# Probabilities times values in three 256-column matmuls into one sum, in place of a 512-column and a 256-column one into two

### Which function is being tuned?

```python
q = (x @ Wq).reshape(h, n, d); k = (x @ Wk).reshape(h, n, d); v = (x @ Wv).reshape(h, n, d)
a = jnp.einsum('hnd,hmd->hnm', q, k) * d ** (-0.5)
a = a + adj + adj
mask = adj == 0.0
a = jnp.where(mask, -1000000.0, a)
a = jax.nn.softmax(a, axis=-1)
a = jnp.where(mask, 0.0, a)
out = jnp.einsum('hnm,hmd->hnd', a, v)
out = out.transpose(1, 0, 2).reshape(n, h * d)
x = layernorm(x + out @ Wout)
```

### What was edited?

The two matmuls of a block become three of 256 columns, all into the first half of the bank, with the high part of the probabilities as weights in the first two. With one sum in place of two, one VectorE instruction adds a tile instead of two, and the semaphore between the two is gone.

```diff
-        summed, rden_ready, pv_done, half_added, added = (
-            sem("summed"), sem("rden_ready"), sem("pv_done"), sem("half_added"), sem("added"))
+        summed, rden_ready, pv_done, added = (
+            sem("summed"), sem("rden_ready"), sem("pv_done"), sem("added"))
...
                     rows = min(P, N - t * P)
-                    for half, done in enumerate((half_added, added)):
-                        if half == 1:
-                            dve.wait_ge(half_added, h * TILES + t + 1)
-                        nc.vector.scalar_tensor_tensor(
-                            out=acc[0:rows, t, :], in0=pv[b][0:rows, half * D:(half + 1) * D],
-                            scalar=rden[0:rows, b:b + 1], in1=acc[0:rows, t, :], op0=ALU.mult, op1=ALU.add
-                        ).then_inc(done, 1)
+                    nc.vector.scalar_tensor_tensor(
+                        out=acc[0:rows, t, :], in0=pv[b][0:rows, 0:D], scalar=rden[0:rows, b:b + 1],
+                        in1=acc[0:rows, t, :], op0=ALU.mult, op1=ALU.add).then_inc(added, 1)
...
                         hi, lo = (pt[:, k * P:k * P + rows] for pt in pt2[b])
 
-                        nc.tensor.matmul(pv[b][0:rows, :], hi, v2[:, k, :, :].rearrange("p i n -> p (i n)"),
-                                         start=k == 0, stop=False)
-                        last = nc.tensor.matmul(pv[b][0:rows, 0:D], lo, v2[:, k, 0, :],
-                                                start=False, stop=k == TILES - 1)
+                        for n, (part, i) in enumerate(((hi, 0), (hi, 1), (lo, 0))):
+                            last = nc.tensor.matmul(pv[b][0:rows, 0:D], part, v2[:, k, i, :],
+                                                    start=k == 0 and n == 0, stop=k == TILES - 1 and n == 2)
                     last.then_inc(pv_done, 1)
```

### Where does the old version spend its time?

How to read it: one execution, slowest core, us unless ns; L and a number is a source line. 1 busy time by engine, 2 the same in 40 slices (tenths; PEclk the granted TensorE clock), 3 DMA queues, 4 the chain that set the end, 5 groups by cost and what they waited for, 6 DMA issues and landing times.

```text
span 1022.9 us, 15153 instructions
## 1 busy us (share of the span) xinstructions
PE 1008.8 (99%) x5902; PEld 901.1 (88%) x5902; DVE 551.5 (54%) x881; ACT 386.9 (38%) x455; POOL 162.5 (16%) x207
## 2 busy tenths in 40 slices
PE   7999999999999999999999999999999999999997
PEld 6999999988888888888888888888888898889886
DVE  5300001699875557555665566556655665566556
ACT  4333334433353335333533343334333443344332
POOL 0000000422221121112111211121112111211110
PEclk9999999999999999999999999999999999999999
DMA  8534476780130013001300120012001200100001
GB/s 295 222 154 208 181 308 248 294 268 6 55 119 0 0 55 119 0 0 54 114 5 0 54 103 15 0 54 91 27 0 54 82 37 0 54 0 0 0 0 54
DMA packets 16881, 85.21 MB, mean 83 GB/s; under 512 B 1286, under 2 KB 6042, under 8 KB 14052
## 3 DMA queue, kind: packets, MB, share of 16 engines
q1 hardware_dynamic: 16868, 85.05, 22.3%
HBM read 50.38 MB, written 34.66 MB: 83 GB/s over the span
## 4 chain that ended last, share of the span: by engine, by line
PE 97%; DVE 1%; DMA 1%; issue 0%; ACT 0%; SPq 0%; POOL 0%; POOLq 0%
PE ps L649 32%; PE ps L667 21%; PE ps L635 18%; PE ps L669 11%; PE ps L657 10%; PE ps L692 6%; DMA land<-in_wk 1%; DVE acc L550 0%; DVE acc L533 0%; ACT pt_hi L403 0%; DVE wk_lo L466 0%; ACT wk_hi L359 0%; DVE stats L539 0%; SPq L225 0%; POOL acc L290 0%
## 5 line engine op out<-in xcount | busy, mean ns | idle before, releaser
L667 PE MATMUL ps<-v,pt_hi 128*128 128x512 f32 (+1 forms) x968 | 346.6, 399 | 0.0
L403 ACT ACTIVATE pt_hi<-ps 128x1408 fp32r<-128x1408 f32 x88 | 118.5, 1347 | 406.7 <-PE ps L657 406.7
L669 PE MATMUL ps<-v,pt_lo 128*128 128x256 f32 (+1 forms) x968 | 270.6, 280 | 0.0
L509 DVE CUSTOM_DVE_ANT_0 prob<-ps,edge,floor 128x1354 f32<-128x1354 f32 x88 | 143.0, 1625 | 159.6 <-issue 159.6
L667 PEld LDWEIGHTS ps<-v,pt_hi 128*128 128x128 f32 (+1 forms) x968 | 177.5, 183 | 41.0
L649 PE MATMUL ps<-k_lo,q_hi 128*128 128x512 f32 x528 | 194.6, 369 | 0.0
L649 PE MATMUL ps<-k_hi,q_hi 128*128 128x512 f32 x528 | 194.3, 368 | 0.0
L649 PE MATMUL ps<-k_hi,q_lo 128*128 128x512 f32 x528 | 193.9, 367 | 0.0
L516 DVE TENSOR_TENSOR pt_lo<-ps,pt_hi 128x1408 fp32r<-128x1408 f32 x88 | 142.9, 1624 | 74.6 <-ACT pt_hi L403 74.6
L669 PEld LDWEIGHTS ps<-v,pt_lo 128*128 128x128 f32 (+1 forms) x968 | 179.0, 185 | 0.0
L317 POOL TENSOR_TENSOR q_hi<-qraw,zeros 128x256 fp32r<-128x256 f32 x88 | 70.7, 804 | 632.8 <-PE ps L649 632.8
(11 more groups left out here) (73 smaller groups left out, 1004.9 us busy)
## 6 DMA issues: line engine op xcount, KB each, us to landing
kraw<-k_spill SPq DMA_DIRECT2D x8, 1354.0 KB, 6.1
qraw<-q_spill SPq DMA_DIRECT2D x8, 1354.0 KB, 6.0
vraw<-v_spill SPq DMA_DIRECT2D x8, 1354.0 KB, 6.0
k_spill<-out_buf SPq DMA_DIRECT2D x4, 1804.0 KB, 5.7
v_spill<-out_buf SPq DMA_DIRECT2D x4, 1804.0 KB, 5.7
q_spill<-out_buf SPq DMA_DIRECT2D x4, 1804.0 KB, 5.7
edge<-in_adj SPq DMA_DIRECT2D x10, 677.0 KB, 10.6
k_spill<-out_buf SPq DMA_DIRECT2D x2, 1808.0 KB, 9.2
```

The source lines that it names most:

```text
L403: nc.scalar.activation(pt2[b][0][:, :], ptp, ACT.Copy).then_inc(pt_hi, 1)
L509: nc.vector.tensor_tensor_reduce(out=prob[b][:, 0:N], in0=score, in1=edge[t][:, :], scale=2.0, scalar=floor[:, t:t + 1], op0=ALU.add, op1= ...
L667: nc.tensor.matmul(pv[b][0:rows, :], hi, v2[:, k, :, :].rearrange("p i n -> p (i n)"), start=k == 0, stop=False)
L669: last = nc.tensor.matmul(pv[b][0:rows, 0:D], lo, v2[:, k, 0, :], start=False, stop=k == TILES - 1)
```

### How fast was the old version?

| | before |
|---|---|
| median of 3 runs | 1025.05 us (1024.67 to 1026.03) |
| span of the profiled execution | 1022.9 us |
| mean granted TensorE clock | 0.998 |
| TensorE matmul busy | 1008.8 us (99%), 5902 instructions |
| VectorE busy | 551.5 us (54%), 881 instructions |
| ScalarE busy | 386.9 us (38%) |
| GpSimd busy | 162.5 us (16%) |
| chain that ended last, by engine | PE 97%, DVE 1%, DMA 1% |

### What did the forecast say?

TensorE was taken to bound the kernel. 1025.05 us less 4 for the groups' pace and 0.7 at the end gave about 1020.5 us, 8 in 10 between 1014 and 1027.

### Faster or slower?

Slower: a run takes 0.95% more time than it did.

| | before | after |
|---|---|---|
| median | 1025.07 us (1024.67 to 1026.03, 4 runs) | 1035.4 us (1033.78 to 1035.56, 4 runs) |
| ratio | | 1.0095, 95% interval 1.0082 to 1.0109 |
| span of the profiled execution | 1022.9 us | 1033.5 us |
| mean granted TensorE clock | 0.998 | 0.998 |
| TensorE matmuls | 5902 | 6870 |

The account below looks back on a forecast made before the run.

Parts of the forecast that it names:

- That TensorE bounds the kernel, and only its pace and the end count: Whole kernel: TensorE matmuls busy 99% of the span, waiting 7.4 us, so only its group pace and VectorE's final work matter.
- That the pace of the new form can be read off another line of the same kernel: Probabilities-times-values groups: line 692's 114 ns matmuls give 342 ns for three, taking 3 to 5 us off over 968 groups.
- The 0.345 us from which the prediction started: Probabilities-times-values groups before: distance of the starts from 599.98 to 604.12, with 0.35 to 0.353 in busier stretches.
- The way in which it could end slower: Same groups: 118 ns matmuls beside other engines' traffic plus a third weight load, 354 ns or more, about 1030 us; slower 0.12.
- The end: After the last matmul: VectorE drops one addition each for the last two tiles, 0.49 us each, 0.7 us saved in all.

### Why was the prediction wrong?

**The main cause.** The cut of one 512-column matmul and one 256-column one into three of 256 columns made each group of 768 columns take 360 ns instead of 347 (where all 128 weight columns are used). With the cut alone, both sums and both additions kept, the kernel took 1036.1 us and the stage 354.1 us, which is the whole loss. In the changed kernel 10.8 us more in this stage (343.2 to 354.0) less 0.8 us that the single addition saves at the end gives 10.0 of the 10.3 us measured. The new matmuls start 120 ns apart. They do so because of where the moving operand, the values' tile, lies: with that tile 64 bytes earlier, and nothing else touched, they start 113 to 114 ns apart, a group takes 340 ns, the stage 338.7 us, and the changed kernel 1019.5 us.

**That TensorE bounds the kernel, and only its pace and the end count: right.** It was 99% busy in both, waited 7.4 us in both, and with VectorE's 43 us less no wait of TensorE became shorter.

**That the pace of the new form can be read off another line of the same kernel: this step failed.** The value projection (V times that head's rows of Wout) runs 256-column matmuls in threes, with the same pattern of weights, at 113 to 114 ns, so the prediction took 342 ns for a group and 3 to 5 us off. Shape, number of terms, weight loads and accumulation are the same in both; the place of the moving operand isn't. It stands 192 bytes past a multiple of 256 from the weights there, and at a multiple of 256 here. Moving the projection's operand to such a multiple slowed its matmuls from 113 to 120 ns on average, in one run; moving the values to 192 past one sped theirs up from 120 to 113 to 114. Each direction gives the other stage's number. A warning stood in the changed stage itself: the 256-column matmul of the pair took 117 ns there (the median distance to the next start), and three at that pace are 351 ns, already more than the pair's 347. The 0.345 us from which the prediction started is of groups that use 74 weight columns, 88 of the 968; this mattered little.

**The way in which it could end slower was named with a wrong cause and about half the size.** The prediction tied 118 ns to the traffic of other engines and to one more weight load from tiles that they write, and came to 354 ns and 1030 us. But the 120 ns are there when the others are nearly idle as well: in the kernel after, groups start at 600.48 and 600.84, 0.36 us apart, and between them ScalarE, GpSimd and the DMA engines did nothing and VectorE ran only two instructions on one element a partition, of 0.21 and 0.17 us:

```profile
600.44 0.21 DVE L520 SCALAR_TENSOR_TENSOR den<-eabs,nabs,dsum 128x1 f32<-128x1 f32 x1
600.48 0.40 PE L664 MATMUL ps<-v,pt_hi 128*128 128x256 f32 x2
...
600.69 0.17 DVE L524 RECIPROCAL rden<-den 128x1 f32<-128x1 f32 x1
...
600.84 0.40 PE L664 MATMUL ps<-v,pt_hi 128*128 128x256 f32 x2
```

With weights read from the values' tile, or the moving operand from the probabilities' tile, the 120 ns stayed. The few slower matmuls at the head of the projection, which led to this thought, have not been explained.

**The end: right.** From the end of the last matmul to the end of the last VectorE instruction it was 2.99 us before (1016.33 to 1019.32) and is 2.21 us after (1027.68 to 1029.89), 0.8 us less, where 0.7 had been forecast. The chain of waits at the end, after, has one addition where before it had two:

```profile
1019.96 7.73 PE ps L664 x65
1027.69 0.03 issue
1027.71 0.49 DVE acc L530
1028.21 0.02 issue
1028.23 0.44 DVE stats L535
...
1029.47 0.41 DVE acc L546
```

**A fixed price for one more matmul, and the weight load.** The Trainium skill, page "TensorE: Matmul & The Clock Gate", section "Back-to-back issue gap", gives for an isolated matmul at the full clock a gap of the columns divided by 2.4, plus 2.5 ns, and says that in a stream with weight loads both operations set the spacing. By the formula one more matmul in a group of the same columns costs 2.5 ns, which is an estimate of 2.4 us over 968 groups. The runs here show +13 ns at the original place of the values (347 to 360) and -12 ns at the place 64 bytes earlier (352 to 340), so the measurement decides against a fixed price.

The same page, section "LDWEIGHTS (loading the stationary operand)", gives the weight columns divided by 1.2 ns, 107 ns for 128. A matmul of 256 columns streams for as long as such a load lasts (256 divided by 2.4 is 107 ns), and this may be why these matmuls are touchy about the place. It is an inference, no run took the load away, and the traces speak on both sides. In favour of it: with 74 weight columns the changed matmuls start 117 to 118 ns apart with the tile at its original place and 116 to 117 with it 64 bytes earlier, so that with the shorter load the place matters little. Against it: with the tile 64 bytes earlier the matmuls with the shorter load are slower than those with 128 weight columns (116 to 117 against 113 to 114 ns), and for the pair of 512 and 256 columns the same move costs as much with 74 weight columns (344 to 350 ns a group) as with 128 (347 to 352). Nor does every load of 128 columns keep the starts 107 ns apart:

```profile
L653 PEld LDWEIGHTS ps<-ident,prob 128*128 128x128 f32 x880 | 100.7, 140 | 0.7
L653 PEld LDWEIGHTS ps<-ident,prob 74*128 74x128 f32 x88 | 6.6, 141 | 0.0
```

Both kinds of transpose load 128 columns in about 140 ns (the last number but one of a line is the mean duration of a load in ns), but those with 128 moving columns start 109 ns apart and those with 74 only 64 ns.

**What stays open.** The runs show that the place of the moving operand sets the pace, not how. The weight loads are a little longer too where the pace is slow. These are the loads of the changed matmuls in the kernel after, and then with the values' tile 64 bytes earlier:

```profile
L664 PEld LDWEIGHTS ps<-v,pt_hi 128*128 128x128 f32 x1760 | 273.7, 192 | 0.0
L665 PEld LDWEIGHTS ps<-v,pt_hi 128*128 128x128 f32 x1760 | 265.4, 188 | 0.0
```

In the value projection they went from 188 to 189 or 190 ns when its moving operand was moved. Which of the two holds up the other isn't shown. In both stages the tiles that the weights came from stood at the same place within 256 bytes in every kernel, so a place relative to the weights and an absolute place of the moving operand are not told apart. Why the 512-column pair is best at the place where the 256-column form is worst isn't known either.

### What carries over to other kernels?

Where TensorE is the bound, the pace of a matmul form measured in one stage is not yet its price in another: compare where the operands lie too, within 256 bytes. Before a change of form is dropped or kept over 1%, shift the moving operand's tile by some 64 bytes both ways; here 64 bytes turned a change from a ratio of 1.0095 into one of 0.9954, both against the unshifted kernel before. The work that the change took from an engine nobody waits for, 43 us, came back as 0.8 us, and only at the end.

### What did the runs show of the hardware?

| first byte of the values' tile, from before | pair, 512 and 256 columns: ns a group, stage, time | three of 256 columns: ns a group, stage, time |
|---|---|---|
| as before | 347, 343.2 us, 1025.1 us | 360, 354.0 us, 1035.4 us |
| +32 bytes | not run | 350, 346.4 us, 1028.6 us |
| +64 bytes | 352, 347.1 us, 1028.6 us | 353, 348.6 us, 1030.5 us |
| -64 bytes | 352, 348.2 us, 1029.9 us | 340, 338.7 us, 1019.5 us |

The same matmul of 256 float32 columns with a load of 128 weight columns starts every 113, 117, 118 or 120 ns on average over a stretch, by the place of its moving operand, at the full clock of 2.4 GHz (granted 0.998 to 1.000) in all of these runs. For 113 and 120 ns nothing else was moved (-64 bytes); with +32 and +64 bytes the tiles behind the values moved along. The Trainium skill, page "TensorE: Matmul & The Clock Gate", section "Step-by-step: what each phase is for", has it that "Loading the next tile's weights doesn't steal SBUF read bandwidth from the running matmul." If so, the 6 to 7 ns between the best and the worst place have another source than that; no run here separates the two reads, and the traces show only that the weight loads are longer as well, 192 against 188 ns.
